# Attention outputs copied by ScalarE and normalised by GpSimd, fills issued by SyncE

### Which function is being tuned?

```
x = x + xattn(layernorm(x), ctx, ctx)     # x (4, 512, 512), ctx (4, 512, 128), 32 query heads, 8 key/value heads of 16
x = x + ffn(layernorm(x))                 # 8 experts of width 352, top 2, plus a shared one

xattn: scores = einsum('bkgsd,bktd->bkgst', qh, kh) * scale
       attn   = softmax(scores, axis=-1)
       out    = einsum('bkgst,bktd->bkgsd', attn, vh)
ffn:   routed = sum over the two best experts of (silu(x w1) * (x w3)) w2, weighted
       shared = (silu(x sw1) * (x sw3)) sw2
```

### What was edited?

ScalarE copies the turned output of a unit from `psM` to a new two-buffer tile `on` in SBUF, after the third step's exponentials of the next unit, which frees the bank. VectorE inverts the sums from `on`. GpSimd multiplies and adds to x, one unit after every second weight piece from piece 9 on, and the rest after the last piece. The 32 fills go from GpSimd to SyncE, one behind each unit's store. `identh` moves into memory that later holds weights.

```
+            on = sb(st, "on", [P, 2, ST, G, VW], F32)
 ...
 sync:
                     def store(u):
-                        sp.wait_ge(s_mfree, m_at["out", u] + 1)
+                        sp.wait_ge(s_ob, u + 1)
 ...
+                    def fill(f):
+                        e, c = divmod(f, 4)
+                        share = SHARE * P
+                        sp.dma_start(xs_d[N + e * share:N + (e + 1) * share, c * cq:(c + 1) * cq].rearrange("(t p) c -> p t c", p=P),
+                                     zrow[:, c // 3].unsqueeze(1).to_broadcast([P, SHARE, cq])).then_inc(s_fill, 16)
 ...
                     for u in range(UNITS):
                         if u + NSLOT - 1 < UNITS:
                             load_unit(u + NSLOT - 1)
                         if u + 1 < UNITS:
                             send_row(u + 1)
                         if u:
                             load_x(u)
                         if u:
                             store(u - 1)
+                        if u == 0:
+                            sp.wait_ge(s_zero, 3)
+                        if u < 4 * E:
+                            fill(u)
                     store(UNITS - 1)
+                    sp.wait_ge(s_fill, 16 * 4 * E)
 ...
 tensor: (the bank two items back is free after the maximum, or after ScalarE's copy)
-                        if at >= 2:
-                            pe.wait_ge(s_mfree, at - 1)
+                        wait_bank(pe, at)
 ...
 vector:
-                    def normalise(u):
-                        at = m_at["out", u]
-                        dve.wait_ge(s_mready, at + 1)
-                        o = psM[:, at % 2, 0].rearrange("p (t g c) -> p t g c", t=ST, g=G)
-                        to = ob[:, u % 2].rearrange("p t (g d) -> p t g d", g=G)
-                        nc.vector.reciprocal(rec[:], o[:, :, :, HD]).then_inc(s_rec, 1)
-                        dve.wait_ge(s_rec, u + 1)
-                        nc.vector.tensor_tensor(o[:, :, :, 0:HD], o[:, :, :, 0:HD],
-                                                rec[:].unsqueeze(3).to_broadcast([P, ST, G, HD]),
-                                                ALU.mult).then_inc(s_scaled, 1)
-                        dve.wait_ge(s_scaled, u + 1)
-                        dve.wait_ge(s_x[u % 2], 16 * (u // 2 + 1))
-                        nc.vector.tensor_tensor(to, to, o[:, :, :, 0:HD], ALU.add).then_inc(s_mfree, 1)
+                    def invert_sums(u):
+                        dve.wait_ge(s_ofree, u + 1)
+                        if u:
+                            dve.wait_ge(s_scaled, u)
+                        nc.vector.reciprocal(rec[:], on[:, u % 2, :, :, HD]).then_inc(s_rec, 1)
 ...
-                                if t == 2 and h == 0 and u:
-                                    normalise(u - 1)
-                    normalise(UNITS - 1)
+                                if t == 3 and h == 0 and u:
+                                    invert_sums(u - 1)
+                    invert_sums(UNITS - 1)
 ...
 scalar:
+                    def take_out(u):
+                        at = m_at["out", u]
+                        act.wait_ge(s_mready, at + 1)
+                        if u >= 2:
+                            act.wait_ge(s_ob, u - 1)
+                        o = psM[:, at % 2, 0].rearrange("p (t g c) -> p t g c", t=ST, g=G)
+                        nc.scalar.activation(on[:, u % 2], o[:, :, :, 0:VW], ACT.Copy).then_inc(s_ofree, 1)
 ...
+                            if t == 2 and u:
+                                take_out(u - 1)
                     copy_out(UNITS - 1)
+                    take_out(UNITS - 1)
 ...
 gpsimd:
+                    LEAD = 9
 ...
+                    def normalise(u):
+                        pool.wait_ge(s_rec, u + 1)
+                        o = on[:, u % 2, :, :, 0:HD]
+                        nc.gpsimd.tensor_tensor(o, o, rec[:].unsqueeze(3).to_broadcast([P, ST, G, HD]),
+                                                ALU.mult).then_inc(s_scaled, 1)
+                        pool.wait_ge(s_scaled, u + 1)
+                        pool.wait_ge(s_x[u % 2], 16 * (u // 2 + 1))
+                        to = ob[:, u % 2].rearrange("p t (g d) -> p t g d", g=G)
+                        nc.gpsimd.tensor_tensor(to, to, o, ALU.add).then_inc(s_ob, 1)
 ...
-                        if p % 2 == 0:
-                            fill(p // 2)
+                        if p >= LEAD and (p - LEAD) % 2 == 0:
+                            normalise((p - LEAD) // 2)
+                    for u in range((PIECES - 1 - LEAD) // 2 + 1, UNITS):
+                        normalise(u)
                     pool.wait_ge(s_wlo, PIECES)
-                    pool.wait_ge(s_zd, 16 * (4 + 4 * E))
+                    pool.wait_ge(s_zd, 16 * 4)
```

More of the change, by code:

```diff
@@ L125, in xattn_ffn_kernel @@
             stage = early(1, B * NPART * BLK * S, F16).rearrange("p (b a k s) -> p b a k s", b=B, a=NPART, k=BLK)
-            identh = sb(st, "identh", [P, P], F16)
+            identh = early(0, P, F16)
             bst = sb(st, "bst", [P, 4, 6], F32)
@@ L165, in xattn_ffn_kernel @@
             s_sready, s_sfree, s_mready, s_mfree = (sem(st, f"b_{n}") for n in ("sready", "sfree", "mready", "mfree"))
-            s_pv, s_ocopy, s_rec, s_scaled = (sem(st, f"b_{n}") for n in ("pv", "ocopy", "rec", "scaled"))
+            s_pv, s_ocopy, s_ofree, s_rec, s_scaled, s_ob = (
+                sem(st, f"b_{n}") for n in ("pv", "ocopy", "ofree", "rec", "scaled", "ob"))
             s_w = [sem(st, f"b_w{i}") for i in range(2)]
-            s_wsc, s_whi, s_wlo, s_zero, s_zd = (sem(st, f"b_{n}") for n in ("wsc", "whi", "wlo", "zero", "zd"))
+            s_wsc, s_whi, s_wlo, s_zero, s_zd, s_fill = (sem(st, f"b_{n}") for n in ("wsc", "whi", "wlo", "zero", "zd", "fill"))
             ORDER = (0, 2, 1, 3)
@@ L201, in xattn_ffn_kernel, with wait_bank @@
             m_item("out", UNITS - 1)
+            m_key = {at: key for key, at in m_at.items()}
+            max_at, read = {}, 0
+            for at in range(len(m_at)):
+                if m_key[at][0] == "max":
+                    read += 1
+                    max_at[m_key[at]] = read
+            cq = ROW // 4
+            def wait_bank(engine, at):
+                if at < 2:
+                    return
+                if m_key[at - 2][0] == "max":
+                    engine.wait_ge(s_mfree, max_at[m_key[at - 2]])
+                else:
+                    engine.wait_ge(s_ofree, m_key[at - 2][1] + 1)
             def rows_of(h):
@@ L301, in turn_max @@
                         at = s_at["row", u]
-                        pe.wait_ge(s_mfree, m_at["max", u, ST - 1, HALF - 1] + 1)
+                        pe.wait_ge(s_mfree, max_at["max", u, ST - 1, HALF - 1])
                         if at >= 3:
@@ L547, in _ @@
                     nc.gpsimd.memset(w_scale[:], W_SCALE).then_inc(s_zero, 1)
-                    cq = ROW // 4
                     pool.wait_ge(s_zero, 2)
```

### Where does the old version spend its time?

How to read it: one execution, slowest core, us unless ns; L and a number is a source line. 1 busy time by engine, 2 the same in 40 slices (tenths; PEclk the granted TensorE clock), 3 DMA queues, 4 the chain that set the end, 5 groups by cost and what they waited for, 6 DMA issues and landing times. The chain is left out here.

```text
span 853.0 us, 16255 instructions
## 1 busy us (share of the span) xinstructions
PE 737.2 (86%) x5776; PEld 358.7 (42%) x5776; DVE 535.1 (63%) x860; ACT 453.3 (53%) x864; POOL 441.5 (52%) x416
## 2 busy tenths in 40 slices
PE   2457999999999999999838698969999999999996
PEld 1321232222222232222215465635666666666663
DVE  8978999999999999999426666422223232232322
ACT  3533888888888888888833541212333233333331
POOL 5647999999899999989300004630222222222220
PEclk9999999999999999999977889988999999999999
DMA  7584454455545454453242104762354443444527
GB/s 246 156 238 133 134 148 139 139 140 139 137 134 153 130 148 141 128 147 102 62 136 112 38 25 169 261 216 50 75 96 79 82 94 76 89 85 79 97 38 246
DMA packets 84443, 107.40 MB, mean 126 GB/s; under 512 B 41880, under 2 KB 53720, under 8 KB 84304
## 3 DMA queue, kind: packets, MB, share of 16 engines
q1 hardware_dynamic: 66128, 56.35, 23.9%
q0 software_dynamic: 17664, 49.77, 22.1%
q10 hardware_dynamic: 576, 0.26, 0.1%
HBM read 60.45 MB, written 49.17 MB: 129 GB/s over the span
## 5 line engine op out<-in xcount | busy, mean ns | idle before, releaser
L406 DVE TENSOR_REDUCE nmax<-psM 128x2 f32<-128x1024 f32 x256 | 300.9, 1220 | 24.8 <-PE psM L297 24.5
L481 ACT ACTIVATE pr<-psS 128x512 f32<-128x512 f32 x512 | 276.2, 592 | 70.4 <-PE psS L320 67.9
L331 PE MATMUL psO<-pr,va 128*32 128x256 f32 x2048 | 165.1, 394 | 9.0 <-ACT ot L495 8.2
L802 POOL DMA_INDIRECT sum_scratch<-yo,num x39 | 60.7, 1557 | 206.6 <-ACT yo L982 190.0
L864 PE MATMUL psH<-W,xh 128*128 (+1 forms) x440 | 137.6, 320 | 3.5 <-issue 2.2
L864 PE MATMUL psU<-W,xh 128*128 (+1 forms) x440 | 137.6, 320 | 0.0
L297 PE MATMUL psM<-ks,qs 48*128 48x512 f16 x512 | 107.9, 402 | 28.3 <-DVE ob L420 20.1
L1044 DVE SCALAR_TENSOR_TENSOR gg<-psU,gg 128x352 f32<-128x352 f32 x55 | 28.8, 524 | 146.0 <-ACT gg L964 146.0
L964 ACT ACTIVATE gg<-psH 128x352 f32<-128x352 f32 x55 | 25.5, 464 | 169.0 <-PE psU L864 169.0
L320 PE MATMUL psS<-qs,ks 49*128 49x512 f16 x512 | 106.2, 389 | 0.0
L890 PE MATMUL psY<-W,gh 128*128 (+1 forms) x330 | 101.2, 389 | 4.1 <-ACT gh L970 2.4
(11 more groups left out here) (138 smaller groups left out, 890.4 us busy)
## 6 DMA issues: line engine op xcount, KB each, us to landing
wst<-in_L_ffn_w_dram POOLq DMA_DIRECT2D x32, 352.0 KB, 3.7
slots_in_scratch<-zrow POOLq DMA_DIRECT2D x32, 322.5 KB, 4.7
xt<-slots_in_scratch SPq DMA_DIRECT2D x39, 258.0 KB, 3.0
q_scratch<-W SPq DMA_DIRECT2D x24, 256.0 KB
qs<-q_scratch SPq DMA_DIRECT2D x64, 96.0 KB, 2.5
xr<-sum_scratch SPq DMA_DIRECT2D x19, 256.0 KB, 4.8
W<-in_x_dram SPq DMA_DIRECT2D x16, 256.0 KB, 8.3
ob<-in_x_dram SPq DMA_DIRECT2D x32, 128.0 KB, 2.8
```

The costliest lines, as they stand in the source:

```text
L331: last = nc.tensor.matmul(psO[32 * g:32 * g + 32, cols], va[:, u // UN * ST + t, k * VW:k * VW + 32], pr[:, t % 2, g, cols], start=(t == 0 ...
L406: nc.vector.tensor_reduce(to, psM[:, at % 2], AX.X, ALU.max, negate=True).then_inc(s_mfree, 1)
L481: nc.scalar.activation(pr[:, t % 2, g], psS[at % 3][:], ACT.Exp, scale=SCALE / Q_SCALE).then_inc(s_sfree, 1)
L802: nc.gpsimd.indirect_dma_start(out=sum_d, out_offset=bass.IndirectOffsetOnAxis(ap=num[:, r % 4].bitcast(U32), axis=0), in_=yo[:, (K_ROUTED ...
```

### How fast was the old version?

| | us |
|---|---|
| median of 3 runs (853.53 to 854.14) | 853.89 |
| the profiled execution | 854.67 |
| its span | 853.0 |
| busy in the 100 us from 200 to 300: TensorE | 91.54 |
| VectorE | 92.59 |
| ScalarE | 82.24 |
| GpSimd | 89.91 |

### Did it help?

Change in run time: +3.1%.

The changed kernel takes 881.05 us (median of 4 runs, 878.63 to 881.99) against 854.01 before: a ratio of 1.0313, interval 1.0291 to 1.0335. It is slower by 27 us. The profiled span is 880.3 us against 853.0.

A forecast was written before the change was run, and what follows sets the result against it. The prediction took GpSimd's late, slow normalising, passed on by SyncE's order, as the bound: +20 us at unit 29, 1 gained by the last units, 2 for the tail, so 853.9 + 21 = 875 us, range 864 to 886.

The forecast's parts named there:

- VectorE gains by the change: Attention stage: two passes of about 0.42 us per unit leave VectorE; by that alone units of about 10.4 us save some 25 us.
- GpSimd becomes the pace: Attention stage: two weight pieces and a normalisation take GpSimd 11.25 us, no less than a unit before.
- the late start: Attention stage: GpSimd first normalises at 123.5 us, output ready near 94; SyncE's store order passes this on, slack never regained.
- The tail: End of the attention stage, after the last units: the longer way to the next stage costs 2 us.
- The feed-forward stage: The stage after attention: it only shifts, with no cost of its own.
- the start of unit 29: Late in the attention stage: unit 29 begins near 421 us, before near 401, so +20 us.
- the last units: End of the attention stage: the last units gain 1 us.
- The rivals: Follow-up theories, no chance given: fills on SyncE's queue hold up rows and loads, or ScalarE with its added copy is the bound.

### Why the prediction held, and which terms were mis-sized

The main cause of the 27 us: GpSimd normalised the first unit only after ten weight pieces, at 124.9 us, though its reciprocal was ready at 97.9. SyncE's store of that unit waited for it, with the row of maxima of a later unit behind the store, and TensorE stood still for 22.5 us. With GpSimd starting four pieces earlier, and nothing else changed, the kernel took 859.62 us instead of 881.05.

- **VectorE gains by the change.** The prediction said units of about 10.4 us, and some 25 us saved, if nothing else came in the way. From 60 to 400 us TensorE's matmuls into `psM` waited 19.4 us for the bank that VectorE's addition held; after the change they wait for it no more. With the order mended (GpSimd starting four pieces earlier, SyncE storing one unit later) and one operation left out of each weight piece, which makes the low parts of the weights wrong, units took 10.55 us and the kernel 839.06. The gain is there, about 15 us of the 25; in that run the longer way to the end of the stage, below, was still to pay.
- **GpSimd becomes the pace.** Predicted were 1.4 us per normalisation and 11.25 us for two pieces with one. The trace has 0.63 and 0.68 us for the two operations and 11.14 us a unit. With the late start mended in GpSimd's and SyncE's order, the kernel took 853.05 us, as long as before; with one operation left out of each piece as well, 839.06.
- **The late start is handed on by SyncE and is not regained.** Predicted: unit 0 normalised at 123.5 us, unit 26 at 416, unit 29 some 20 us later than before. The trace: 124.9, 414.6, and ScalarE's copy of the row inside unit 29 at 425.99 against 404.49 us, 21.5 later. With the store put one unit later in SyncE's order alone, the kernel took 872.94 us, 8 less; then the single buffer of reciprocals made VectorE wait 16.9 us for the same late GpSimd.
- **The tail was sized too small.** The prediction put 2 us on the way from the last unit to the next stage; it was 4.5. The extra copy and GpSimd's slower operations are 0.9 of it. The larger part, 3.6, is that the next stage began 6.0 us after the last store was issued, against 2.4 before. The prediction had no term for it: at the end of the stage GpSimd runs a `DRAIN` of 6.31 us, behind its last addition, and ends it at 463.6 us, where SyncE was through at 460.0. In all five runs in which GpSimd normalised to the end it took 6.31 us. With the fills alone moved, or with both operations on VectorE, GpSimd came to it at 381 us, it took 5.78 us and was hidden, and the stage began 2.4 us after the last store. Why a `DRAIN` on GpSimd takes so long stays open.
- **The feed-forward stage did not only shift.** It took 2 us more (416.5 against 414.4). The four other runs in which GpSimd normalised to the end lie between 414.9 and 415.6, the two others in which it was done early at 413.5 and 414.3. So about 1 us may go with GpSimd working last, and the rest is within the spread of single profiles; neither was tested.

The sum as measured: 21.5 for the start of unit 29, 0.8 less for the last units, 4.5 for the tail, 2.0 behind it: 27. The prediction had 20, 1 less, 2 and 0: 21, and so 875 us where 881 was measured. All four terms missed to the same side, so no error covered another.

The rivals fell. With the fills alone moved to SyncE the kernel before took 854.41 us, so their place in the queue is no cost. ScalarE's added copy of 0.40 us is still there where units take 10.55 us.

### What carries over to other kernels?

When work moves to an engine that runs a fixed list of its own, ask where in that list it stands and which in-order queue carries the wait on: one constant (piece 9 or 5) was worth 21 us here, and a store ahead of a transfer that TensorE needs made a background engine the pace. Then compare the paces: GpSimd, which was busy 90% of the time, needed 11.14 us for two pieces and a normalisation even after 0.9 us of issues had left it, and the units alone 10.55. And price an operation by a row with the same operands, in the same memories, beside the same neighbour.

### What did the runs show of the hardware?

- VectorE's operation on two SBUF inputs took 0.43 us alone and 1.32 to 1.49 on average beside GpSimd, at worst 3.16; with one input in PSUM it took 0.43 beside the same work. GpSimd's pieces did not slow down in the run with both operations on VectorE (1.371 us against 1.373 for 704 columns). So the copy to SBUF that frees a bank early made the operations behind it on VectorE three times as long. The kernel with the copy and with both operations on VectorE took 917.2 us.
- After TensorE's wait of 22.5 us the granted clock was low: the slice of 22 us that begins at 110 us shows 0.5, the lower of its two levels (1.2 GHz), the next 0.8, and a group of eight matmuls took 1.08 us instead of 0.64. Near 145 us GpSimd waited 0.99 us for a reciprocal, its only such wait before the last pieces; that the low clock made it is likely and was not tested.
- A `DRAIN` at the end of a stage took 6.31 us on GpSimd behind its last operation, 0.29 to 0.46 on VectorE and 0.43 to 0.63 on ScalarE. In the kernel before it took GpSimd 0.89, 4.2 us after its last operation had ended. So the end of the stage was 3.6 us longer in the runs in which GpSimd worked last (6.0 against 2.4 us from the last store's issue to the next stage).
